# A tower of attention, scan, expert and routed stages: gated rows on GpSimd, residual copies into PSUM, and a routed stage by token halves

### What does this kernel compute?

```python
h = tok(x)                      # retention: ((decay * (q k^T)) v) Wo + bo, PReLU
h = layernorm(h + mamba(h))     # conv, silu, selective scan over 16 states, gate, output
h = layernorm(h + experts(h))   # 16 experts, two of them weighted per token:
    # dispatch = top-2 softmax weights;  out = sum_e dispatch_e * (silu(x w1_e) * (x w2_e)) w3_e
h = layernorm(h + window_attention(h))   # windows of 64, 8 heads, relative bias
h = layernorm(h + routed(h))    # relu(h Wi + bi); two layers relu(shared + routed + h); Wo
```

### Which lines change?

GpSimd multiplies the gated rows of units 2 to 31, into four slots where two were; VectorE keeps units 0 and 1. The order of the first units on TensorE is new (`LEAD` is 5, the grouped start is gone). The identity products for three residuals are gone: ScalarE (before the experts, and in the routed stage) and VectorE (in attention) copy the residual into PSUM. The routed stage goes by token halves, with norm halves between. The next pair's q and k products and the copies of q stand inside the last norm; `pair_done` is signalled once at the start only, and the value product waits for reads of its banks. Banks move accordingly.

```diff
-NORM_EARLY = FFN_UNITS - 8
+NORM_EARLY = FFN_UNITS - 6
-LEAD = 6
-TWO_BANKS = 5
+LEAD = 5
-GROUPED = 4
-UNIT_BANK = (0, 2, 6)
+UNIT_BANK = (6, 2, 0)
+VW_BANK = (0, 2)
...
         def x_gated(j):
-            return scratch[:, 2, (j % 2) * CH:(j % 2 + 1) * CH]
+            k = j % 4
+            return (scratch[:, 2], xc[:, 0])[k // 2][:, (k % 2) * CH:(k % 2 + 1) * CH]
...
# GpSimd
+                for j in range(GATE_ROWS, FFN_UNITS):
+                    c = j // NX
+                    pool.wait_ge(*gate_landed(pair, j))
+                    if j >= 4:
+                        pool.wait_ge(sem["h2_ps"], at(pair, "h2_ps", j - 3))
+                    pool.tensor_tensor(x_gated(j), h[1][:, c * CH:(c + 1) * CH], gate_slot(j), ALU.mult)\
+                        .then_inc(sem["x_gated_pool"], 1)
...
# TensorE
+            def q_product(pair, c):
+                pe.wait_ge(sem["x_loaded"], at(pair, "x_loaded", 16))
+                pe.matmul(ps[:, 6 + c, :], wq_bd[:, :], xT[:, c * CH:(c + 1) * CH], start=True, stop=True)\
+                    .then_inc(sem["q_ps"], 1)
+            def k_product(pair, c):
+                pe.wait_ge(sem["q_sb"], at(pair, "q_sb", c + 1))
+                pe.matmul(ps[:, 6 + c, :], wk_bd[:, :], xT[:, c * CH:(c + 1) * CH], start=True, stop=True)\
+                    .then_inc(sem["k_ps"], 1)
...
+                if pair:
+                    pe.wait_ge(sem["rstd"], at(pair - 1, "rstd", 3 * NN + 2))
                 for t in range(NT):
-                    m = mm(ps[:, 6 + t // 4, ...
+                    m = mm(ps[:, VW_BANK[t // 4], ...
...
                 for j in range(TURN_AT):
                     first(j)
-                    if j in (1, 2):
-                        mm(ps[:, 3 + j, :], ident, h[1][:, (j - 1) * CH:j * CH], start=True, stop=True)
...
-                for j in range(TURN_AT + 1, LEAD):
-                    first(j)
-                for j in range(GROUPED):
-                    first(j + LEAD)
-                    second(j)
-                    if j:
-                        expert_out(j - 1)
-                for j in range(GROUPED, FFN_UNITS, 2):
+                second(0)
+                first(LEAD)
+                second(1)
+                first(LEAD + 1)
+                expert_out(0)
+                for j in range(2, FFN_UNITS, 2):
...
                 for s in range(1, NM + 5):
                     if s < NM:
                         att_scores(s)
-                    if s == 1:
-                        for c in range(NC):
-                            mm(ps[:, 6 + c, :], ident, h[2][:, TOK[c]], start=True, stop=True)
                     if 0 <= s - 2 < NM:
                         att_turn(s - 2)
                     if s == NM + 1:
                         pe.wait_ge(sem["biased"], at(pair, "biased", NM))
                         norm(2, range(NN // NC))
+                    if 0 <= s - 3 < NM:
+                        att_values(s - 3)
+                    if s == NM + 4:
+                        f_in(0)
+                    if 0 <= s - 5 < NM:
+                        att_proj(s - 5)
...
+                routed(0, 0, 0)
+                norm(2, range(NN // NC, NN))
+                routed(0, 0, 1)
+                routed(1, 0, 0)
+                f_in(1)
+                routed(1, 0, 1)
+                routed(0, 1, 0)
+                routed(0, 1, 1)
+                routed_out(0)
+                routed(1, 1, 0)
+                routed(1, 1, 1)
+                norm(3, range(NN // NC))
+                routed_out(1)
+                more = pair + 1 < PAIRS
+                if more:
+                    q_product(pair + 1, 0)
+                norm(3, range(NN // NC, NN))
+                if more:
+                    q_product(pair + 1, 1)
                     for c in range(NC):
-                for c in range(NC):
-                    mm(ps[:, 4 + c, :], ident, h[3][:, c * CH:(c + 1) * CH], start=True, stop=True)
+                        k_product(pair + 1, c)
...
# ScalarE, behind the first norm
+                for c in range(NC):
+                    act.wait_ge(sem["h_ready"], at(pair, "h_ready", NN // NC * (c + 1)))
+                    act.activation(ps[:, 4 + c, :], h[1][:, c * CH:(c + 1) * CH], ACT.Copy).then_inc(sem["h1_kept"], 1)
...
# ScalarE, routed stage
+                f_relu(0)
+                squares(2, range(NN // NC, NN))
+                l_relu(0, 0)
+                roots(2, range(NN // NC, NN))
+                l_relu(1, 0)
+                f_relu(1)
+                keep(0)
+                l_relu(0, 1)
+                keep(1)
+                squares(3, range(NN // NC))
+                l_relu(1, 1)
+                roots(3, range(NN // NC))
+                squares(3, range(NN // NC, NN))
+                if pair + 1 < PAIRS:
+                    q_copy(pair + 1, 0)
+                roots(3, range(NN // NC, NN))
+                if pair + 1 < PAIRS:
+                    q_copy(pair + 1, 1)
...
# VectorE
                 for j in range(FFN_UNITS):
                     multiply(j)
-                    if j + 2 < FFN_UNITS:
-                        gate(j + 2)
...
+                    if s in (2, 3):
+                        dve.tensor_copy(ps[:, 4 + s, :], h[2][:, TOK[s - 2]]).then_inc(sem["h2_kept"], 1)
...
+                f_relu(0)
+                norm(2, range(NN // NC, NN))
+                l_relu(0, 0)
+                f_relu(1)
+                l_relu(1, 0)
+                l_relu(0, 1)
+                l_relu(1, 1)
                 norm(3)
-                dve.memset(m1[:, :], 0.0).then_inc(pair_done, 1)
```

More of the change, by code:

```diff
@@ L285, in first_bank @@
         def first_bank(j):
-            return 2 * (j % 2) if j < TWO_BANKS else 0
+            return 2 * (j % 2) if j < LEAD else 0
         def h2_bank(j):
-            return 6 if j > GATE_ROWS and j % 2 else 2
+            return 6 if j % 2 else 2
         def gate_slot(j):
@@ L311, in x_gated, with gated @@
         def x_gated(j):
-            return scratch[:, 2, (j % 2) * CH:(j % 2 + 1) * CH]
+            k = j % 4
+            return (scratch[:, 2], xc[:, 0])[k // 2][:, (k % 2) * CH:(k % 2 + 1) * CH]
+        def gated(pair, j):
+            if j < GATE_ROWS:
+                return sem["x_gated"], at(pair, "x_gated", j + 1)
+            return sem["x_gated_pool"], at(pair, "x_gated_pool", j - GATE_ROWS + 1)
         def ffn_in(l, g):
@@ L323, in build_tower, with var_chunk @@
         RES_BANK = (0, 4, 6, 4)
-        VAR_BANKS = ((2, 3, 4, 5), (0, 1, 6, 7), (0, 1, 4, 5), (6, 7, 2, 3))
+        VAR_BANKS = ((2, 3, 4, 4), (0, 1, 2, 3), (0, 1, 1, 3), (0, 2, 1, 3))
         def norm_chunk(bank, c):
             return banks(bank)[:, c * NCH:(c + 1) * NCH]
+        def var_chunk(k, c):
+            side = NCH if (k, c) == (0, 3) else 0
+            return ps[:, VAR_BANKS[k][c], side:side + NCH]
         def res_chunk(k, c):
@@ L399, in move @@
                     if j >= GATE_ROWS + GATE_RING:
-                        sp.wait_ge(sem["x_gated"], at(pair, "x_gated", j - GATE_RING + 1))
+                        sp.wait_ge(*gated(pair, j - GATE_RING))
                     for g in range(2):
@@ L516, in folds @@
                 pe.matmul(ps[:, 5, 0:D], v("bv")[0:D].to_broadcast([D, P]), wo_tok[:, :], start=True, stop=True)
-                pe.matmul(ps[:, 6, 0:2], centre, vec[:, VEC["b_proj"]:VEC["b_proj"] + 2], start=True, stop=True)
-                pe.matmul(ps[:, 7, 0:E], sel_dt[:, :], dt_wT[:, :], start=True, stop=True).then_inc(fold_ps, 1)
-            pe.wait_ge(qk_loaded, 16 * 4)
+                pe.matmul(ps[:, 1, 0:2], centre, vec[:, VEC["b_proj"]:VEC["b_proj"] + 2], start=True, stop=True)
+                pe.matmul(ps[:, 3, 0:E], sel_dt[:, :], dt_wT[:, :], start=True, stop=True).then_inc(fold_ps, 1)
+            def q_product(pair, c):
[6 more added lines that the diff above has]
+                    .then_inc(sem["k_ps"], 1)
+            pe.wait_ge(qk_loaded, 16 * 4)
+            pe.wait_ge(pair_done, 1)
+            for c in range(NC):
+                q_product(0, c)
+            for c in range(NC):
+                k_product(0, c)
+            folds()
+            pe.wait_ge(fold_sb, 1)
             for pair in range(PAIRS):
@@ L552, in scores @@
                     pe.wait_ge(sem["q_sb"], at(pair, "q_sb", NC))
-                    pe.wait_ge(sem["k_tok_sb"], at(pair, "k_tok_sb", NC if n else 1))
-                    if n == 2:
+                    pe.wait_ge(sem["k_tok_sb"], at(pair, "k_tok_sb", NC))
+                    if n == 1:
                         pe.wait_ge(sem["vw_sb"], at(pair, "vw_sb", 2))
+                        if pair:
+                            pe.wait_ge(sem["rstd"], at(pair - 1, "rstd", 4 * NN))
                     if n >= 3:
@@ L692, in first @@
                     pe.wait_ge(w12_loaded, 16 * 4)
-                    behind = 2 if j < TWO_BANKS else 1
+                    behind = 2 if j < LEAD else 1
                     if j >= behind:
```

(92 more changed lines are left out.)

56 lines of the change are left out of this document (11 added, 45 removed).

### What did one profiled run look like?

The page is one execution under the profiler, slowest core; times in us unless marked ns, Lnnn a source line. Parts: engine busy times, 40 slices in busy tenths (PEclk is TensorE's granted clock), DMA queues, the critical chain, the costliest instruction groups (busy, mean ns, idle before and its releaser), DMA issues.

```text
span 1409.1 us, 17204 instructions
## 1 busy us (share of the span) xinstructions
PE 1196.1 (85%) x6138; PEld 511.4 (36%) x6138; DVE 958.6 (68%) x960; ACT 613.4 (44%) x871; POOL 470.9 (33%) x253
## 2 busy tenths in 40 slices
PE   7867899987977779998797778999889686899986
PEld 3322343345422234334532223333453232333354
DVE  4589956664659895666465999566637599856663
ACT  1444433446254434335616433433651644343365
POOL 2379910022007990002100898000300199700040
PEclk9979999999997999999998799999999889999999
DMA  9334412320013442232001344222100134322310
GB/s 294 118 107 162 148 63 100 98 61 1 16 49 119 149 164 64 93 98 52 2 15 63 119 160 140 71 97 94 43 1 15 63 135 165 118 69 95 93 33 16
DMA packets 63844, 125.70 MB, mean 89 GB/s; under 512 B 10738, under 2 KB 29074, under 8 KB 63250
## 3 DMA queue, kind: packets, MB, share of 16 engines
q1 hardware_dynamic: 62498, 119.97, 25.4%
q10 hardware_dynamic: 1264, 4.66, 1.2%
HBM read 119.33 MB, written 5.26 MB: 88 GB/s over the span
## 4 chain that ended last, share of the span: by engine, by line
PE 58%; DVE 14%; POOL 11%; ACT 8%; issue 6%; DMA 2%; POOLq 0%; DVEq 0%; SPq 0%; ACTq 0%
PE ps L698 9%; PE ps L713 8%; PE ps L721 8%; DVE scratch L1256 7%; POOL scratch L489 7%; PE ps L560 4%; PE ps L572 4%; PE ps L648 4%; DVE scratch L1245 3%; PE ps L884 2%; PE ps L626 2%; PE ps L592 2%; PE ps L529 2%; DMA scratch<-c_rows 2%; ACT work L1025 1%
## 5 line engine op out<-in xcount | busy, mean ns | idle before, releaser
L489 POOL TENSOR_TENSOR scratch<-scratch 128x1024 f32<-128x1024 f32 x124 | 291.5, 2371 | 322.6 <-DVE scratch L1256 322.6
L648 PE MATMUL ps<-scratch,consts 128*128 128x512 f32 x512 | 255.4, 632 | 15.8 <-POOL scratch L489 15.6
L503 POOL TENSOR_TENSOR scratch<-scratch,rmax 128x1024 f32<-128x1024 f32 x32 | 60.9, 1904 | 534.1 <-DVE rmax L1364 529.4
L1015 ACT ACTIVATE ps<-steps,vec 128x1024 f32<-128x1024 f32 x128 | 143.0, 1117 | 194.6 <-DVE scratch L1256 192.7
L1256 DVE TENSOR_TENSOR_SCAN scratch<-ps,scratch 128x1024 f32<-128x1024 f32 x100 | 225.5, 2278 | 0.5
L1292 DVE TENSOR_TENSOR scratch<-scratch,ps 128x1024 f32<-128x1024 f32 x108 | 131.8, 1221 | 108.4 <-issue 54.2
L626 PE MATMUL ps<-bc,pick 128*128 128x512 bf16 x256 | 86.2, 422 | 118.5 <-DVE scratch L1245 75.9
L1063 ACT ACTIVATE scratch<-ps 128x1024 f32<-128x1024 f32 x108 | 110.6, 1024 | 171.5 <-PE ps L698 171.5
L698 PE MATMUL ps<-h_odd,w 64*128 64x512 f32 x512 | 145.1, 647 | 6.2 <-ACT scratch L1063 6.2
L648 PEld LDWEIGHTS ps<-scratch,consts 128*128 128x128 f32 x512 | 100.8, 203 | 135.7 <-issue 90.7
L1245 DVE TENSOR_TENSOR scratch<-steps,ps 128x1024 f32<-128x1024 f32 x100 | 122.1, 1221 | 33.5 <-PE ps L626 27.4
(11 more groups left out here) (192 smaller groups left out, 1560.9 us busy)
## 6 DMA issues: line engine op xcount, KB each, us to landing
scratch<-c_rows SPq DMA_DIRECT2D x128, 512.0 KB, 3.7
zs<-gate_rows SPq DMA_DIRECT2D x128, 128.0 KB, 2.9
xc<-gate_rows SPq DMA_DIRECT2D x112, 128.0 KB, 2.9
steps<-routed_table SPq DMA_DIRECT2D x128, 64.5 KB, 1.9
decayT<-in_decayT SPq DMA_DIRECT2D x8, 512.0 KB, 7.6
work<-in_table ACTq DMA_DIRECT2D x1, 2064.0 KB, 12.1
routed_table<-work SPq DMA_DIRECT2D x1, 2064.0 KB, 6.4
w<-in_w ACTq DMA_DIRECT2D x4, 512.0 KB, 15.8
```

Source lines behind the costliest of these rows:

```text
L489: pool.tensor_tensor(hc_slot(k), hs_slot(k), c_slot(k), ALU.mult).then_inc(sem["hc_ready"], 1)
L648: m = mm(ps[:, 6 + c, :], ident, hc_slot(k)[:, c * CH:(c + 1) * CH], start=(n == 0), stop=(n == NS - 1))
L1015: act.activation(banks(dA_bank(k)), dt[:, k // NS, :], ACT.Exp, scale=v("A", k % NS))\
```

### How fast was the old version?

| what | value |
|---|---|
| median of 3 runs | 1412.48 us (1411.62 to 1414.23) |
| profiled execution, its span | 1410.96 us, 1409.1 us |
| busy: TensorE (PE), VectorE (DVE), ScalarE (ACT), GpSimd (POOL) | 85%, 68%, 44%, 33% |
| shares of the chain that ended last | PE 58%, DVE 14%, POOL 11%, ACT 8%, issue 6% |
| third pair, from its k products to the next pair's | 712.34 to 1060.41 us |

### What happened to the run time?

New time over old: 0.9825, so faster.

The changed kernel takes 1388.78 us (median of 4, 1388.02 to 1389.14) against 1413.36 us: 24.6 us less, ratio 0.9825 with a 95% interval of 0.9808 to 0.9841. The profiled executions are 1410.96 us before (span 1409.1) and 1389.14 us after (span 1387.3), 21.8 us apart.

What follows compares the result with a forecast made beforehand. TensorE was taken to bound the middle of the expert stage, leaving gains at its ends and at hand-overs between engines. 4 x (4.4 + 3.5 - 1.0) + 3 x 1.7 = 32.7 us gave 1380 us, range 1364 to 1398.

Steps and rivals of the forecast that it cites:

- 3.5 us for the routed stage, 1.9 of it from the residual, less 1 us for the norm: Routed stage, per pair: residual leaves TensorE 1.9 us, overlapping halves 1.6; norm's first half waiting for squares costs 1 back.
- 4.4 us at the ends of the expert stage: Expert stage's first and last units: new order and VectorE freed of gated rows win 4.4 us a pair.
- mostly hides behind the gates: Start of expert stage: the first residual product on TensorE is mostly hidden behind the gates; no separate size given.
- GpSimd's rows come late: Expert units: 0.6 us more open in each of 120, 72 us lost, about 1452 us; slower given 0.04.
- 1.7 us at each next pair: Next pair's start: k and value product no longer follow the last norm, copies still do; 1.7 us, three times.

### Why was the prediction right in direction and too high in size?

The prediction was 1380 us, 32.7 us faster, in a range of 1364 to 1398; the kernel took 1388.78 us, 24.6 us faster. Between the two profiled executions, 21.8 us apart, 12.5 us come from attention's end on and 10.5 from the expert stage. The main cause is the routed stage by token halves (2.2 us a pair at full clock); the rows on GpSimd, the largest single edit, gained nothing.

**The routed stage by halves is the largest single cause.** With the stage put back to whole layers, all else kept, the kernel took 1403.62 us, 14.8 us more, and the stretches from the first half's first product to the next pair 26.1 instead of 22.2 us a pair, about 15.7 us in four pairs. At full clock it is 24.4 against 22.2, so 2.2 us a pair or 8.7 in four; the other 7 us stand in the two pairs in which the clock fell there. The kernel before takes 24.0 us for these stretches at full clock (3.97 and 11.46 in its last pair, 8.54 in the others), but they begin at a product that the change has moved. Counted from the last expert output product to the next pair's first scores, at full clock, the kernel before takes 69.3 us, the one with whole layers 68.5 and the changed one 66.3: 2.2 us for the halves, and 0.8 us for all else that was changed there.

**The step "3.5 us for the routed stage, 1.9 of it from the residual, less 1 us for the norm" came out near in its sum, the last part by luck.** The stretch behind the second half's first product lost 3.93 us, but the second half starts 1.97 us later; net 1.96 us, where 2.5 was forecast. At full clock that stretch went from 11.46 us to 10.22 in the kernel with whole layers, in which the residual has left TensorE, and to 8.75 with the halves: 1.2 and 1.5 us, where 1.9 and 1.6 were counted. (The 8.12 us that the prediction read for the row of routed products stood partly in a fall of the clock; at full clock the row takes 7.41 us.) The 1 us was put on the norm's first half, which now stands ahead of attention's values. That mechanism was wrong: with this order put back the second half's first product came no earlier, 50.35 us behind the last expert output product at full clock against 50.39, and the total was 1389.17 us. In the kernel before it is 49.31 us, so the second half does come 1.08 us later; that this is near 1 us is luck. Of it, 0.60 us is attention's last output product coming later, which in the third pair before stood ahead of the first half's product,

```profile
1037.00 0.44 PE L842 MATMUL ps<-scratch,to_model 128*64 128x128 f32 x4 [2.02 <-DVE scratch L1375]
...
1037.79 1.13 PE L872 MATMUL ps<-h_odd,fiT 64*128 64x512 f32 x4 [0.34 <-DVE h_odd L1166]
```

and now waits behind it (1025.54 and 1026.60 us in the third pair after). The other 0.48 us lies between that output and the second half's first product, where the first half's ReLU (0.69 us on ScalarE) and first layer (1.14 us on ScalarE, its product on TensorE ahead of the norm's) now stand in the second half's norm. With the stage by whole layers, which takes the layer out of the way, the distance between the halves fell by 1.06 us to 5.24; how much of that is ScalarE's and how much TensorE's is not shown.

**The step "4.4 us at the ends of the expert stage" was over-sized, and half of its reason was wrong.** The stage gained 2.63 us a pair. The step took all idle time of TensorE in two windows (1.6 and 2.8 us) as recoverable. But 1.12 of the 2.8 us lie in attention, behind the last expert output product (992.45 us), and in the whole stage of the third pair TensorE is idle for 3.32 us before and still for 3.65 after: waits went and others came. The step gave the end to VectorE's freed time. With the rows put back on VectorE the stage took 102.8 us against 103.1 and the kernel 1387.35 us: the rows on GpSimd gained nothing in the changed order. What gained was the norm's place, two units later (1.10 us: the norm's product no longer waits 0.95 us for ScalarE's table and squares), the order of the first units (0.57 us: waits of 1.22 and 0.35 us for SiLU went, waits of 0.36 and 0.20 us for SiLU and of 0.71 us for a row came) and the residual (0.56 us: TensorE is rid of 2.1 us of products and waits 1.39 us for the gates where they stood, so "mostly hides behind the gates" was right). The last two are smaller than the scatter between pairs, 0.9 us; the waits in the traces speak for them. About 0.4 us is not attributed.

**The fear that GpSimd's rows come late** came true only at the start, where the first rows come from DRAM. The timeline of the changed kernel there:

```profile
895.11 1.27 POOL L515 TENSOR_TENSOR xc<-h_odd,zs 128x512 f32<-128x512 f32 x1 [26.78 <-DMA zs<-gate_rows]
...
896.98 1.27 POOL L515 TENSOR_TENSOR xc<-h_odd,zs 128x512 f32<-128x512 f32 x1 [0.60 <-DMA zs<-gate_rows]
...
898.30 1.13 PE L740 MATMUL ps<-xc,w 64*128 64x512 f32 x4 [0.71 <-POOL xc L515]
```

One wait of 0.71 us; later two rows take 2.5 us of each 5.5 us of TensorE's work. VectorE's own product stayed at 1220 ns beside them. The Trainium skill (SBUF — State Buffer, section "Who interferes with whom") says that a VectorE instruction with at most one SBUF input, outside the two-port modes, does not contend with GpSimd; by that rule this product, which reads SBUF and PSUM, is not held up, and the trace agrees (1221 ns before, 1220 after).

**The step "1.7 us at each next pair"** was near in size: 1.36 us. Its reason does not carry it. With the routed stage by whole layers, and k and the value product where the change has them, this stretch took 8.91 us, longer than the 8.54 of the kernel before; so their place alone gained nothing, and the gain came with the halves, in which the norm's first half stands ahead of the last output product. It also said that the value product no longer follows the last norm. It does: on TensorE it stands behind the k products (1043.79 and 1045.88 us in the third pair), and the second of these waits for ScalarE's copy of q.

**Not forecast:** the third residual, in attention, had no term; no run put it back alone, so its share stays open. The first scores start 1.0 us later; runs with the same start code had them between 17.0 and 19.8 us, so this is not put down to the change.

### What carries over to other kernels?

An idle gap at the end of a busy stage is not a gain yet: name the wait that ends each part of it and undo the parts one by one, as the cheap edit (moving one norm two units) may gain more than the large one (moving 120 rows to a free engine). Where a stage is a chain through three engines with two independent halves, run one half's layers beside the other's norm, and then look at what of the first half stands in the second half's way: here its first layer took 1.06 us of distance. When an undo moves the total more than the stage that it touches, compare the stages, and bound them by products whose order the change leaves alone: here a product that moved made attention look 1.2 us shorter.

### What did the runs show of the hardware that was not expected?

The low clock moves with the schedule. The kernel before, third pair, then the last pair (us, PE, PEld, DVE, ACT, POOL, clock, DMA):

```profile
1038.00:1042.00 4.00, 2.66 (x8) 1.05 (x6) 0.49 (x2) 2.11 (x6) 0.00 (x0) 0.64 0.00 0
1042.00:1044.60 2.60, 2.16 (x5) 0.66 (x5) 1.05 (x3) 0.41 (x2) 0.00 (x0) 0.50 0.00 0
1386.00:1394.00 8.00, 6.22 (x40) 4.25 (x41) 3.34 (x8) 4.45 (x13) 0.00 (x0) 1.00 0.00 0
```

TensorE, busy 4.05 of the 7 us before these windows, was granted half its clock in the second half's first products here, and a fall stands there or in the routed products behind them in three pairs of four: their routed stretch is 13.1 us, that of the last pair 11.46. The whole-layer run shows it in its second pair:

```profile
684.00:692.00 8.00, 4.84 (x48) 2.53 (x40) 3.00 (x7) 5.26 (x14) 0.00 (x0) 0.79 0.01 2
692.00:700.00 8.00, 7.59 (x35) 6.09 (x36) 2.23 (x6) 2.32 (x7) 0.00 (x0) 0.57 0.00 0
```

In the changed kernel the fall comes earlier, at the end of attention:

```profile
1016.00:1020.00 4.00, 1.90 (x11) 1.63 (x12) 0.42 (x1) 2.83 (x6) 0.00 (x0) 0.95 0.00 0
1020.00:1025.00 5.00, 4.81 (x78) 2.94 (x77) 0.82 (x2) 2.26 (x7) 0.00 (x0) 0.70 0.01 3
```

Its attention takes 44.1 us in the last pair, at full clock, and 45.5 to 46.4 in the others; the kernel before has 45.3 in all four. So the falls cost 1.4 to 2.3 us in each of the three, about what the stretch had gained because it now ends at a product that was moved ahead. The Trainium skill (TensorE: Matmul & The Clock Gate, section "What's actually happening") names two states of this clock, 1.2 and 2.4 GHz; the trace agrees, as a stretch wholly within a fall shows 0.50 and one wholly outside 1.00.

The scan, which no kernel here edits, takes 140.6 to 141.1 us in some pairs and 142.2 to 143.3 in others, in the kernel before (one pair of four) as in every run; the pairs with the longer time have a fall of the clock 83 to 85 us into the scan and the shorter ones do not. That goes together, and was not tried by itself. It moved the totals of the experiments by about 5 us, as much as most of the edits.
